# The fp32 input projection of a fused triangle kernel: two rows of z on each half of the array, 320 output columns, in place of one row on each quarter with 160

## What was changed

A set is now one strip. Its four rows are computed by two matmuls of 64 partitions, one on each half of the array. The moving operand is `w_folded` of 320 columns, with two blocks: the weights of the first row stand over zeros, beside them zeros over the weights of the second. Each matmul writes two rows of 160 columns into one bank. Centring now leaves the strips in their natural order in PSUM, since rows of two strips are no longer interleaved. The folded weights, the packed parameters and the scaling of the weights are 320 columns wide. `keep_z` of ScalarE and of VectorE stands one set earlier.

```diff
+FOLDED = 2 * PROJ
-            put(f"w_in{layer}", PROJ)
+            put(f"w_in{layer}", FOLDED)
...
-        w_folded = sb("w_folded", [128, PROJ])
+        w_folded = sb("w_folded", [128, FOLDED])
...
                 def gate(t):
                     act.wait_ge(s["projected"], t + 1)
-                    src = ps[:, set_bank(t):set_bank(t) + 2, 0:2 * PROJ].rearrange("p b (k n) -> p n k b", n=PROJ)
-                    dst = gate_set(t).rearrange("p (n k b) -> p n k b", k=2, b=2)
+                    src = ps[:, set_bank(t):set_bank(t) + 2, 0:FOLDED].rearrange("p b (r n) -> p n b r", n=PROJ)
+                    dst = gate_set(t).rearrange("p (n b r) -> p n b r", b=2, r=2)
                     act.activation(dst, src[:, 0:GATES, :, :], ACT.Sigmoid).then_inc(s["gated"], 1)
...
                     gate(SPS * g)
                     gate(SPS * g + 1)
-                    gate(SPS * g + 2)
                     if g + 1 < GROUPS:
                         keep_z(g + 1)
+                    gate(SPS * g + 2)
                     gate(SPS * g + 3)
...
                     operands(SPS * g + 1)
-                    operands(SPS * g + 2)
                     if g + 1 < GROUPS:
                         keep_z(g + 1)
+                    operands(SPS * g + 2)
                     operands(SPS * g + 3)
...
                     for u in range(SPG):
-                        slots = ps[:, g, :].rearrange("p (q k h v) -> p q h k v", q=2, k=2, h=2)
-                        last = pe.matmul(slots[:, u // 2, u % 2, :, :], strip(strip_raw, SPG * g + u), centre,
+                        last = pe.matmul(ps[:, g, u * 128:(u + 1) * 128], strip(strip_raw, SPG * g + u), centre,
                                          start=True, stop=True)
...
-                def project(t, k):
-
-                    pair, half = divmod(t, 2)
+                def project(t):
+
                     for b in range(2):
-                        rows = slice((2 * half + b) * CH, (2 * half + b + 1) * CH)
-                        last = pe.matmul(ps[:, set_bank(t) + b, k * PROJ:(k + 1) * PROJ],
-                                         strip(z_strips, 2 * pair + k)[rows, :], w_folded[rows, :],
+                        rows = slice(2 * b * CH, 2 * (b + 1) * CH)
+                        last = pe.matmul(ps[:, set_bank(t) + b, 0:FOLDED], strip(z_strips, t)[rows, :], w_folded[rows, :],
                                          start=True, stop=True)
-                    if k:
-                        last.then_inc(s["projected"], 1)
+                    last.then_inc(s["projected"], 1)
...
-                for t in range(SETS + 1):
-                    if t > 0:
-                        project(t - 1, 1)
-                    if t < SETS:
-                        if t % SPS == 0:
-                            wait_z(pe, n, t // SPS)
-                        if t < 3:
-                            pe.wait_ge(s["squared"], set_bank(t) + 2)
-                        else:
-                            pe.wait_ge(s["operands"], t - 2)
-                        project(t, 0)
+                for t in range(SETS):
+                    if t % SPS == 0:
+                        wait_z(pe, n, t // SPS)
+                    if t < 3:
+                        pe.wait_ge(s["squared"], set_bank(t) + 2)
+                    else:
+                        pe.wait_ge(s["operands"], t - 2)
+                    project(t)
                     if t % SPS == 1 and t // SPS + 1 < GROUPS:
                         turn_z(t // SPS + 1)
...
+    def of_pair(matrix):
+
+        return np.tile(blocks(matrix, 2, 1), (2, 1))
+
-        put(f"w_in{n}", rows(np.concatenate(w_in, axis=1)))
+        put(f"w_in{n}", of_pair(np.concatenate(w_in, axis=1)))
```

More of the change, by code:

```diff
@@ L65, in triangle @@
         if biased:
-            put(f"bias_in{layer}", PROJ)
+            put(f"bias_in{layer}", FOLDED)
             put(f"bias_out{layer}", CH)
@@ L154, in build @@
         outs = ab[:, FREE:FREE + 5 * BANK]
-        scaled_in, biased_in = (part_sums[:, i * PROJ:(i + 1) * PROJ] for i in range(2))
-        scaled_out, biased_out = part_sums[:, 2 * PROJ:2 * PROJ + 128], part_sums[:, 2 * PROJ + 128:2 * PROJ + 128 + CH]
+        scaled_in, biased_in = (part_sums[:, i * FOLDED:(i + 1) * FOLDED] for i in range(2))
+        scaled_out, biased_out = part_sums[:, 2 * FOLDED:2 * FOLDED + 128], part_sums[:, 2 * FOLDED + 128:2 * FOLDED + 128 + CH]
         extra_wide = gates[:, FREE:2 * FREE]
@@ L278, in build @@
         fold_bank = {0: 1, 1: 1, 3: 4}
-        W1_AT = PROJ + 128 + CH
+        W1_AT = FOLDED + 128 + CH
         shifted_bank = (5, 6, 7, 1)
@@ L462, in keep_weights @@
                 act.wait_ge(weights_mixed, TRIANGLES.index(n) + 1)
-                act.activation(w_folded[:, :], bank(b, PROJ), ACT.Copy)
-                act.activation(w_out[n][:, :], ps[:, b, PROJ:PROJ + 128], ACT.Copy)
+                act.activation(w_folded[:, :], bank(b, FOLDED), ACT.Copy)
+                act.activation(w_out[n][:, :], ps[:, b, FOLDED:FOLDED + 128], ACT.Copy)
                 if n == 0:
                     act.activation(w1_sum[:, :], ps[:, b, W1_AT:W1_AT + TAPS], ACT.Copy).then_inc(w1_kept, 1)
-                act.activation(c_out[n][:, :], ps[:, b, PROJ + 128:PROJ + 128 + CH], ACT.Copy).then_inc(weights_kept, 1)
+                act.activation(c_out[n][:, :], ps[:, b, FOLDED + 128:FOLDED + 128 + CH], ACT.Copy).then_inc(weights_kept, 1)
             def keep_strips(n):
@@ L682, in operands @@
                     dve.wait_ge(s["gated"], t + 1)
-                    lin = ps[:, set_bank(t):set_bank(t) + 2, 0:2 * PROJ].rearrange("p b (k n) -> p n k b", n=PROJ)
-                    gate = gate_set(t).rearrange("p (n k b) -> p n k b", k=2, b=2)[:, 0:2 * CH, :, :]
+                    lin = ps[:, set_bank(t):set_bank(t) + 2, 0:FOLDED].rearrange("p b (r n) -> p n b r", n=PROJ)
+                    gate = gate_set(t).rearrange("p (n b r) -> p n b r", b=2, r=2)[:, 0:2 * CH, :, :]
                     dst = ab[:, :].rearrange("p (c r) -> p c r", r=SIDE)[:, :, t * SET_ROWS:(t + 1) * SET_ROWS]
-                    dst = dst.rearrange("p c (k b) -> p c k b", b=2)
+                    dst = dst.rearrange("p c (b r) -> p c b r", b=2)
                     dve.tensor_tensor(dst, lin[:, GATES:PROJ, :, :], gate, ALU.mult).then_inc(s["operands"], 1)
@@ L858, in fold @@
                 pe.wait_ge(weights_in, TRIANGLES.index(n) + 1)
[L859 to L862, removed]
+                pe.matmul(out[:, 0:FOLDED], centre, scaled_in, start=True, stop=False)
+                pe.matmul(out[:, 0:FOLDED], average, biased_in, start=False, stop=True)
+                pe.matmul(out[:, FOLDED:FOLDED + 128], centre, scaled_out, start=True, stop=True)
+                pe.matmul(out[:, FOLDED + 128:FOLDED + 128 + CH], ones[:, :], biased_out, start=True, stop=True)\
                   .then_inc(weights_mixed, 1)
@@ L1183, in triangle @@
         if bias_in:
-            put(f"bias_in{n}", rows(np.tile(np.concatenate(bias_in), (CH, 1))))
+            put(f"bias_in{n}", of_pair(np.tile(np.concatenate(bias_in), (CH, 1))))
             put(f"bias_out{n}", of_strip(np.tile(bias_out, (CH, 1)))[:, 0:CH])
```

## The program it belongs to

```python
zn = layernorm(z, ln_in_w, ln_in_b)                       # over the 32 channels
a = sigmoid(zn @ Wga + bga) * (zn @ Wla + bla)            # 32 -> 32
b = sigmoid(zn @ Wgb + bgb) * (zn @ Wlb + blb)
k = einsum('bimc,bmjc->bijc', a, b)                       # one 128x128x128 product a channel
out = sigmoid(zn @ Wgo + bgo) * (layernorm(k, ln_o_w, ln_o_b) @ Wlo + blo)
x = x + out
```

## Baseline

| | |
|---|---|
| time, median of 3 runs | 357.96 us (356.48 to 361.8) |
| the profiled execution's own time | 357.95 us |
| its span in the trace | 355.9 us |
| mean granted TensorE clock | 0.808 |
| TensorE matmul busy | 295.9 us (83%) |
| VectorE, ScalarE, GpSimd busy | 222.7, 155.5, 135.6 us |
| projection matmuls (L929), share of the chain that ended last | 18% |
| turning z (L921), the same share | 6% |
| gate (L491), x96 | 46.8 us busy, 491 ns each |
| operands (L687), x96 | 39.9 us busy, 422 ns each |

### Profiler output for the unedited kernel

One profiled execution on the slowest core, in us unless ns is written; L12 is line 12 of the kernel. 1 busy time (PEld: TensorE's weight loads), 2 busy tenths in 40 slices (PEclk: granted clock), 3 DMA queues, 4 the chain that ended last, 5 costly groups with the idle time before them and its releaser, 6 DMA issues.

```text
span 355.9 us, 6198 instructions
## 1 busy us (share of the span) xinstructions
PE 295.9 (83%) x2177; PEld 241.6 (68%) x2177; DVE 222.7 (63%) x597; ACT 155.5 (44%) x308; POOL 135.6 (38%) x172
## 2 busy tenths in 40 slices
PE   3796988899989887888999868988789778989980
PEld 3685766799956776656899547943478556779960
DVE  1697734439559778444396595368977954238736
ACT  3465344347424264344374253344726444438320
POOL 2040583000375402962504750199831180000285
PEclk9999556579996995555699999999989755559996
DMA  7200000000000000000000000000000000000006
GB/s 254 103 3 0 3 0 2 0 2 0 2 2 0 2 0 2 0 3 0 2 0 2 0 3 0 0 3 0 0 2 0 3 0 2 0 2 0 2 0 236
DMA packets 2761, 5.62 MB, mean 16 GB/s; under 512 B 304, under 2 KB 432, under 8 KB 2736
## 3 DMA queue, kind: packets, MB, share of 16 engines
q1 hardware_dynamic: 2448, 4.76, 3.7%
q10 hardware_dynamic: 288, 0.51, 0.4%
HBM read 3.18 MB, written 2.10 MB: 15 GB/s over the span
## 4 chain that ended last, share of the span: by engine, by line
PE 63%; DVE 19%; POOL 6%; ACT 5%; issue 4%; DMA 2%; POOLq 0%; DVEq 0%; SPq 0%; ACTq 0%
PE ps L929 18%; PE ps L977 7%; PE ps L909 6%; PE ps L921 6%; PE ps L1001 5%; PE ps L882 4%; PE ps L985 4%; DVE stats L614 3%; DVE ab L780 3%; PE ps L995 3%; ACT gates L491 3%; DVE square L678 2%; PE ps L1071 2%; PE ps L1007 2%; POOL strip_raw L438 2%
## 5 line engine op out<-in xcount | busy, mean ns | idle before, releaser
L929 PE MATMUL ps<-w_folded,square 32*128 32x160 f32 x768 | 82.3, 485 | 24.1 <-DVE square L678 10.3
L929 PEld LDWEIGHTS ps<-w_folded,square 32*128 32x128 f32 x768 | 63.3, 301 | 41.1 <-DVE square L678 13.8
L491 ACT ACTIVATE gates<-ps 128x384 f32<-128x384 f32 x96 | 46.8, 491 | 75.6 <-PE ps L929 74.4
L687 DVE TENSOR_TENSOR ab<-ps,gates 128x256 f32<-128x256 f32 x96 | 39.9, 422 | 55.6 <-ACT gates L491 53.7
L400 POOL TENSOR_TENSOR ab<-gates,rstd x22 | 29.1, 1358 | 95.6 <-DVEq L762 95.6
L780 DVE TENSOR_TENSOR ab<-ps,ab 128x512 f32<-128x512 f32 x24 | 16.0, 680 | 20.4 <-PE ps L1007 20.4
L870 PE MATMUL ps<-params,x 128*128 128x128 f32 x96 | 19.6, 357 | 10.1 <-DMA params<-params_dram 4.5
L1001 PE MATMUL ps<-w_out_folded,strip_raw 128*128 128x128 f32 x192 | 26.0, 278 | 1.1 <-ACT strip_raw L535 1.1
L614 DVE BATCH_NORM_STATS2 stats<-strip_raw 128x6 f32<-128x512 f32 x32 | 20.6, 680 | 9.3 <-ACT strip_raw L473 9.3
L1001 PEld LDWEIGHTS ps<-w_out_folded,strip_raw 128*128 128x128 f32 x192 | 23.3, 192 | 4.1 <-issue 2.3
L870 PEld LDWEIGHTS ps<-params,x 128*128 128x128 f32 x96 | 14.3, 182 | 16.0 <-DVE x L784 6.7
(11 more groups left out here) (150 smaller groups left out, 551.0 us busy)
## 6 DMA issues: line engine op xcount, KB each, us to landing
x<-x_grid SPq DMA_DIRECT2D x8, 256.0 KB, 6.1
x_new_grid<-x SPq DMA_DIRECT2D x8, 256.0 KB, 2.0
params<-params_dram SPq DMA_DIRECT2D x1, 553.0 KB, 7.0
params<-params_dram ACTq DMA_DIRECT2D x1, 438.5 KB, 5.6
params<-params_dram ACTq DMA_DIRECT2D x1, 64.0 KB, 3.7
```

The costliest lines, as they stand in the source:

```text
L491: act.activation(dst, src[:, 0:GATES, :, :], ACT.Sigmoid).then_inc(s["gated"], 1)
L687: dve.tensor_tensor(dst, lin[:, GATES:PROJ, :, :], gate, ALU.mult).then_inc(s["operands"], 1)
L929: last = pe.matmul(ps[:, set_bank(t) + b, k * PROJ:(k + 1) * PROJ], strip(z_strips, 2 * pair + k)[rows, :], w_folded[rows, :], start=True, ...
```

## Forecast, written ahead of the run

A TensorE, ScalarE and VectorE ring bounds the projection, then VectorE. Three projections save 25.5 us, next stages perhaps 1.5 us each; less 1 to 2 us for weights and a late clock: 24 us net, 334 us, range 319 to 362.

## Measured

The edit saved 10.5% of the run time.

The changed kernel took 320.53 us (median of 4 runs, 319.97 to 321.62) against 357.34 us before (4 runs on the same chip): a ratio of 0.895, 95% interval 0.888 to 0.902. The profiled execution took 321.62 us, its span 319.6 us against 355.9, and the mean granted clock of TensorE went from 0.808 to 0.958.

What follows compares the result with a forecast made beforehand.

Steps and rivals of the forecast that it cites:

- a ring of matmuls, turn, gate, operands and copy of z: Old projection: closed ring of TensorE, ScalarE and VectorE sets the pace, 5.4 us a group, mean about 5.2.
- The halves free the clock: Projection: TensorE becomes as dense as in the products, its clock expected to rise after the first group or so.
- The order of the copy takes the idle time away.: Projection: copy one set earlier runs beside matmuls, removing TensorE's standstill of 0.5 to 1.5 us a group.
- 8.5 us saved: Projection, per triangle: 26.5 us against some 35 us before, so 8.5 us saved, 25.5 us for three.
- 1.3 groups at 5.6 us: New projection, per triangle: about 1.3 groups at 5.6 us, then six at 3.2 us, make 26.5 us.
- VectorE becomes the limit: New projection: VectorE's operands, copy and scaling set the pace, about 3.0 us a group, 3.2 with waits.
- 0.56 us a set: New projection on TensorE: 320 columns take 0.56 us at the products' rate, both halves running side by side.
- 1.5 us each time: Stage after each projection: begins at the full clock, worth perhaps 1.5 us each time.
- 1 to 2 us: Weights: scaling, folding and copying the wider weights cost 1 to 2 us in all.
- 24 us net: Whole kernel: net saving of 24 us after wider weights and some late rise of the clock, giving 334 us.
- The other side, 364 to 372 us: Projection: clock stays at 1.2 GHz or weight loads hide less well, 5.5 to 6 us a group; slower by over 2% 0.13.
- Its second condition: Projection, slower case: halves hide their weight loads less well than the quarters did; a group takes 5.5 to 6 us.

## Review

### Why the prediction was right in direction, and too small

The kernel went from 357.34 to 320.53 us; 334 had been forecast, with a range of 319 to 362. The main cause is TensorE's clock in the three input projections. Before, it was 0.50 of full (1.2 GHz) in all three, but for 3.4 us of the first; after, it is low for 3.4 us at the head of each and full from then on. The projections took 110 us before and 73 after, which is the whole gain. With the new tiles (halves) alone, and the copies of z in their old order, some 25 of the 37 us were there; at the full clock the earlier copy of z then took the wait out and brought the other 12.

- **What held the projection before.** The forecast said: a ring of matmuls, turn, gate, operands and copy of z, at 5.4 us a group with VectorE's copy and about 5.2 on average, at 1.2 GHz. That was so; groups of 5.5 and 4.9 us alternate. When both copies were moved two sets ahead in the old kernel, a group at 1.2 GHz took 4.46 us.
- **The halves free the clock.** Forecast as likely; shown. With the halves alone, the copy of z left in its old place, the kernel was at 0.931 of the time before, and TensorE, busy for 16.1 of 21 us, had the full clock. With the old quarters and both copies two sets earlier, which left no gaps, it was busy for 19.8 of 20 us and had 1.2 GHz. When those quarters streamed their 160 columns twice, 320 in all, with the same instructions in the same order (half of the projection was overwritten), the clock was full in the first two projections from the head on. In its third projection, where the clock did fall, it was back after 3.4 us, against 20.5 with 160 columns. So it is the columns streamed in a matmul that tell the two apart, not the gaps, nor the height of the tile; that weight loads take a smaller share of the time with them was not varied by itself. What differed was how soon the clock came back: the quarters of 160 columns without gaps had it too, after 14 to 24 us. The Trainium skill, TensorE: Matmul & The Clock Gate, section "What's actually happening", says that the throttled state is the default and that activity releases it. The traces agree in so far as the clock stands at 1.2 GHz at the head of a projection, after a pause, and rises with work. They differ if activity is read as the profile's busy time: TensorE was busy for 19.8 of 20 us and stayed at 1.2 GHz.
- **"The order of the copy takes the idle time away."** Right for the changed kernel: the wait is gone from its chain, and putting the copy back behind the third set cost some 12 us (0.931 of the old time against 0.895). On the old quarters the same move gave about 1% only, and a move by two sets gave 8%. That last edit alone reaches 0.920, two thirds or more of the change's gain, partly by a gapless 4.46 us a group at 1.2 GHz and partly since the clock rose after 14 to 24 us. The forecast had not weighed that the waits alone were worth this much.
- **The failed step is a size: "8.5 us saved" a triangle.** Measured were 11.3, 12.5 and 12.8 us, 36.6 in place of 25.5. Two terms share it. The old projections were put at 35 us and were 35.7, 37.1 and 37.1, 4.9 us more in all. The new ones were put at 26.5 and were 24.4, 24.7 and 24.3, 6.2 us less in all, because 1.3 groups at 5.6 us (7.3 us) had been set down for the slow start, while the low clock lasted 3.4 us.
- **"VectorE becomes the limit", 3.2 us a group.** The number is right (3.19), the limit wrong. TensorE was busy for 18.00 of 18 us and VectorE for 12.4. The terms "0.56 us a set", worked out from full-array products, and 0.52 for the turn were too low: four sets take 2.60 us, 0.65 each, and a turn 0.59, together 3.19 where 2.8 was forecast for TensorE. That this is also VectorE's forecast time is luck.
- **The next stage, "1.5 us each time".** Together the three gave 0.4 us and not 4.5. The first gained 2.3 us of folding and transposes at the full clock and the third 1.9 us, mostly products at the full clock; the second lost 3.8 us, to a new wait told of below.
- **"1 to 2 us" for the wider weights.** 1.5 us, at the head of the first triangle, mostly on TensorE: folding the weights took 2.1 us and not 1.0. Two other kernels with the old weights reached the end of this stretch 0.6 us late as well, so the price may be 0.9 to 1.5 us.
- **The sum.** 25.5 us for the projections, 4.5 for the next stage and 1.5 off for the weights make 28.5 us; "24 us net" took another 4.5 off, put down to a late rise of the clock and priced by nothing. No run shows such a cost beside the slow start, which was already in the 26.5 us. Against the 24 us the projections brought 11.1 more and this term 4.5 more, the next stage 4.1 less: 35.5 us, where 36.3 us of span were measured. The measured time lies 1.5 us above the lower end of the range.
- **The other side, 364 to 372 us.** By its own terms, 0.3 to 0.8 us more in each of some 22 groups, it is 364 to 375. It needed the clock to stay at 1.2 GHz, and no run with denser streaming showed that. Its second condition, weight loads less well hidden in halves, is the other way round: at the full clock a set whose matmuls stream 320 columns took 0.65 us in halves and 0.79 in quarters. With the 160 columns that quarters need, they lose nothing: a group took 3.04 us at the full clock, against 3.19 in halves. That the two halves run side by side follows from 2.60 us for eight matmuls of 320 columns, 0.325 us each, where the product's rate gives 0.56 for one. The Trainium skill, TensorEngine Tiling (Array Packing), section "Key Properties", says that different tiles can load weights and multiply in parallel, and the trace agrees.

### What to carry to other kernels

Look at the granted clock of a stage before counting its columns: a stage of small tiles can show TensorE busy all the time and still run at 1.2 GHz, as here for 20 us on end, and then a form that streams twice the columns, half of them zeros, can be much faster. Try the order of the copies first, since it costs nothing: on the old kernel the two copies moved ahead by two sets gave 8%. And price the slow start by how long the clock was low, not by a number of groups; once the clock is full, padding that sits in a ring of waits is paid in full.

### What the hardware showed that was not expected

- **Padding paid.** Three matmuls a group whose results are never read made the old kernel 4.5% faster (0.955), since they brought the clock up; without gaps, the same padding made it slower (0.943 against 0.920).
- **VectorE held up by GpSimd.** In the second triangle VectorE masks the last 512 columns, 0.69 us before the change. After it this one instruction took 4.26 us, and the products waited for it:

```profile
143.12 7.36 POOL L197 TENSOR_TENSOR ab<-ab,params 128x1024 f32<-128x1024 f32 x5
...
148.63 4.26 DVE L197 TENSOR_TENSOR ab<-ab,params 128x512 f32<-128x512 f32 x1
150.38 1.96 POOL L388 TENSOR_TENSOR const_rows<-params,c_out 128x1024 f32<-128x1024 f32 x1
...
153.03 1.19 PE L971 MATMUL ps<-ab 128*128 128x128 f32 x4 [3.51 <-DVE ab L197]
```

  GpSimd worked on its masks without a pause from 135.04 to 150.47 us and went straight on to the next operation; VectorE's ended at 152.89, half a us behind that. TensorE stood still for 3.5 us meanwhile, and the clock was at 1.2 GHz from 152.5 to 155.9 us, in the first products, whose 64 records took 8.76 us against 7.15. In the kernel before, GpSimd had been idle for 2.6 us when the last operands came, and VectorE's mask began 0.04 us ahead of GpSimd's:

```profile
173.22 0.69 DVE L196 TENSOR_TENSOR ab<-ab,params 128x512 f32<-128x512 f32 x1
173.26 1.77 POOL L196 TENSOR_TENSOR ab<-ab,params 128x256 f32<-128x256 f32 x2 [2.58 <-DVE ab L687]
```

  So it was in all seven kernels of this case other than the changed one: VectorE came first and took 0.69 us, and GpSimd's two last masks took 0.90 us on average, against 0.70 in the changed kernel, where VectorE came second. The faster projection had caught up with GpSimd's masks, and so the order turned round. The Trainium skill, SBUF — State Buffer, section "SBUF: two separate sides", says that a VectorE operation with two SBUF inputs and a GpSimd operation that reads SBUF exclude each other on a shared pair of ports, and that the one that starts first has the pair for its whole instruction. The traces agree on who is held up. That VectorE was held through several GpSimd instructions (the end of one mask, two masks of 0.70 us and one operation of 1.96 us) goes beyond one whole instruction, and why is open. No run was made to vary it alone.
